# Attention over 16 pairs of batches: the order of all engines' work in a step rearranged, and the maxima transposed in one matmul a half

### What is the reference?

```python
# b=32, T=256 targets and sources, 8 heads of 8 channels
x = x + xattn(_layernorm(x), ctx_2048, Wq, bq, Wk, bk, Wv, bv, Wo, bo)
x = x + ffn(_layernorm(x), w_fc, w_proj)

def xattn(x, c, ...):
    q = rotary(split_heads(Wq @ x + bq)); k = rotary(split_heads(Wk @ c + bk))
    v = split_heads(Wv @ c + bv)
    scores = jnp.einsum('bhtc,bhsc->bhts', q, k) / math.sqrt(8)
    p_attn = jax.nn.softmax(scores, axis=-1)
    out = jnp.einsum('bhts,bhsc->bhtc', p_attn, v)
    return Wo @ merge_heads(out) + bo

def ffn(x, w_fc, w_proj):                      # 256 -> 640 -> 256
    h = jnp.square(jax.nn.relu(x @ ternary(w_fc).T))
    return h @ ternary(w_proj).T
```

### What was edited?

The exponents follow the maxima by 18 heads instead of 20 (`BEHIND`). The eight attention parts of a pair run in two runs of four (slots 15 and 7) instead of four runs of two (slots 11, 15, 3, 7). The maxima of a half are laid out so that both 128-row tiles turn in one transpose of 80 columns (48 in use, the rest zero) where two of 24 columns were. Most other work moves to other slots on TensorE, ScalarE and VectorE, the banks' order follows, and SyncE issues `load_residual` ahead of the store of the second half's maxima.

```diff
@@ -39,6 +39,8 @@
...
 MROWS = ROWS + PARTS
+MAX_TURNED = PARTS * HEADS * TT
+MAX_COLUMNS = (PARTS + 2) * HEADS * TT
 RING = 3
@@ -50,11 +52,16 @@
...
-BEHIND = 4
+BEHIND = 2
 SMALL = [("wo", 5), ("ffn2", 6), ("xT", 5)]
 BANKS = 4
-BESIDE = {0: [("kq", 0)], 4: [("max1", 3), ("hid0", 6)], 6: [("hid1", 6)], 8: [("v", 2)],
-          10: [("raw", 4)], 12: [("max0", 2)], 14: [("back", 4)]}
+BESIDE = {1: [("kq", 0)],
+          3: [("max1", 3)],
+          4: [("hid0", 6)],
+          6: [("hid1", 6)],
+          9: [("v", 2)],
+          10: [("raw", 4)],
+          12: [("max0", 2), ("back", 4)]}
 UNITS = [unit for k in range(G)
@@ -199,10 +206,10 @@
...
-        maxima = sb("maxima", [P, TT, G], F32)
-        max_rest = sb("max_rest", [P, TT, HEADS], F32)
-        max_parts = sb("max_parts", [P, 2, TT, PARTS, HEADS], BF16)
-        max_rows = sb("max_rows", [PARTS * HEADS, 2, T], BF16)
+        maxima = sb("maxima", [P, G, TT], F32)
+        max_rest = sb("max_rest", [P, HEADS, TT], F32)
+        max_parts = sb("max_parts", [P, 2, PARTS + 2, HEADS, TT], BF16)
+        max_rows = sb("max_rows", [MAX_TURNED, 2, P], BF16)
@@ -251,6 +258,7 @@
...
         s_id16 = sem("ident16_made")
+        s_spare = sem("spare_columns_filled")
         s_prep = sem("prep_step")
@@ -460,10 +468,9 @@
...
                     load_ffn_weights()
-                if is_first(s):
                     load_late()
+                load_residual(s.back(3))
                 store_maxima(s.back(3), 1)
-                load_residual(s.back(3))
                 load_rows(s.back(1))
@@ -479,6 +486,7 @@
         def _(pool):
...
             pool.memset(ones16[:], 1.0).then_inc(s_fill, 1)
+            pool.memset(max_parts[:, :, PARTS:PARTS + 2, :, :], 0.0).then_inc(s_spare, 1)
...
             def fill_values(u):
@@ -575,8 +583,8 @@
...
                         act.wait_ge(s_mrow[b][n.back(1).slot], n.back(1).turns(16))
-                    turned = src[:, 0:P].bitcast(BF16)
-                    act.activation(max_rows[:, b, :], turned[0:PARTS * HEADS, :], ACT.Copy).then_inc(s_mk, 1)
+                    turned = src[:, 0:P // 2].bitcast(BF16)
+                    act.activation(max_rows[:, b, :], turned[0:MAX_TURNED, :], ACT.Copy).then_inc(s_mk, 1)
...
             def keep_raw(n):
@@ -660,38 +668,36 @@
...
             def whole_step(s):
-                maxima_of, attending, ending, feeding, leaving = (s.back(d) for d in range(2, 7))
                 for k in range(G):
-                    exp(ending if k < BEHIND else attending, (k - BEHIND) % G)
+                    exp(s.back(4 if k < BEHIND else 3), (k - BEHIND) % G)
                     if k == 1:
                         keep_kq(s)
-                    if k == 2 and isinstance(s.j, int) and s.c == 1:
-                        weight_sum(0)
-                        weight_sum(1)
+                    if k == 2:
+                        if isinstance(s.j, int) and s.c == 1:
+                            weight_sum(0)
+                            weight_sum(1)
+                    if k == 3:
+                        keep_max(s.back(3), 1)
                     if k == 4:
-                        keep_max(attending, 1)
-                    if k == 5:
-                        relu(leaving, 0)
+                        relu(s.back(6), 0)
                     if k == 6:
-                        relu(leaving, 1)
+                        relu(s.back(6), 1)
                     if k == 7:
-                        square(leaving)
+                        square(s.back(6))
                     if k == 8:
-                        keep_raw(ending)
-                        keep_v(maxima_of)
-                    if k == 9:
+                        keep_raw(s.back(4))
+                        keep_v(s.back(2))
+                    if k == 12:
                         high(s)
-                    if k == 10:
+                        keep_max(s.back(2), 0)
+                        norm2(s.back(5))
+                    if k == 13:
+                        keep_attended(s.back(4))
+                        x2_high(s.back(5))
+                    if k == 14:
+                        middle(s)
+                    if k == 15:
                         norm1(s.back(-1))
-                    if k == 12:
-                        keep_max(maxima_of, 0)
-                        norm2(feeding)
-                    if k == 13:
-                        middle(s)
-                    if k == 14:
-                        keep_attended(ending)
-                    if k == 15:
-                        x2_high(feeding)
...
             def step(s):
@@ -790,14 +796,14 @@
...
                     dve.wait_ge(s_sc, n.times(G, k + 1))
-                    dve.tensor_reduce(maxima[:, :, g], max_ps[:, k % 2, :, :], AX_X, ALU.max, negate=True)\
+                    dve.tensor_reduce(maxima[:, g, :], max_ps[:, k % 2, :, :], AX_X, ALU.max, negate=True)\
                         .then_inc(s_mx, 1)
...
             def split_max(n, b, i):
...
                 if n.real:
-                    m = maxima[:, :, b * HEADS:(b + 1) * HEADS]
-                    part = [max_parts[:, b, :, p, :] for p in range(PARTS)]
+                    m = maxima[:, b * HEADS:(b + 1) * HEADS, :]
+                    part = [max_parts[:, b, p, :, :] for p in range(PARTS)]
                     if i:
@@ -878,40 +884,45 @@
...
             def whole_step(s):
-                maxima_of, ending, feeding, leaving = s.back(2), s.back(4), s.back(5), s.back(6)
-                split_max(s.back(3), 1, 0)
-                split_max(s.back(3), 1, 1)
                 for k in range(G):
-                    if k == 8:
-                        split_max(maxima_of, 0, 0)
-                        split_max(maxima_of, 0, 1)
-                    head_max(maxima_of, k)
                     if k == 0:
-                        x2_low(leaving)
                         split_max(s.back(3), 1, 2)
                         split_max(s.back(3), 1, 3)
-                    if k in (2, 3, 6):
-                        ln1(s.back(-1), (2, 3, 6).index(k))
-                    if k in (4, 5, 6, 7):
-                        ln2(feeding, k - 4)
+                    if k == 2:
+                        ln1(s.back(-1), 0)
                     if k == 8:
-                        if is_last(leaving):
-                            hidden_low(leaving)
-                        split_max(maxima_of, 0, 2)
-                        split_max(maxima_of, 0, 3)
+                        split_max(s.back(2), 0, 0)
+                        split_max(s.back(2), 0, 1)
+                        split_max(s.back(2), 0, 2)
+                    if k == 11:
+                        ln2(s.back(5), 4)
+                        divide(s.back(4))
+                    head_max(s.back(2), k)
+                    if k == 5:
+                        ln1(s.back(-1), 1)
+                        ln2(s.back(5), 0)
+                    if k == 6:
+                        ln2(s.back(5), 1)
+                        ln2(s.back(5), 2)
+                    if k == 7:
+                        ln1(s.back(-1), 2)
+                        ln2(s.back(5), 3)
+                        if isinstance(s.j, int) and s.c == 1:
+                            prepare_means()
+                            for i in range(2):
+                                make_ternary(i)
                     if k == 9:
+                        split_max(s.back(2), 0, 3)
+                    if k == 10:
+                        invert(s.back(4))
+                    if k == 13:
+                        finish(s.back(6))
+                    if k == 14:
                         ln1(s.back(-1), 3)
-                    if k == 10:
-                        ln2(feeding, 4)
-                    if k == 7 and isinstance(s.j, int) and s.c == 1:
-                        prepare_means()
-                        for i in range(2):
-                            make_ternary(i)
-                    if k == 11:
-                        invert(ending)
-                        divide(ending)
-                    if k == 13:
-                        finish(leaving)
+                    if k == 15:
+                        x2_low(s.back(5))
+                        split_max(s.back(2), 1, 0)
+                        split_max(s.back(2), 1, 1)
                 if is_first(s):
@@ -1001,14 +1011,13 @@
             def turn_max(n, b, s):
...
                 if n.real:
-                    turned = claim_unit(f"max{b}", s)[:, 0:P].bitcast(BF16)
+                    turned = claim_unit(f"max{b}", s)[:, 0:P // 2].bitcast(BF16)
                     if b == 0 and is_first(n):
                         pe.wait_ge(s_id16, 1)
+                        pe.wait_ge(s_spare, 1)
                     pe.wait_ge(s_mc, n.times(8, 4 * b + 4))
-                    for t in range(TT):
-                        mm = pe.transpose(turned[0:PARTS * HEADS, t * P:(t + 1) * P],
```

(61 more changed lines are left out.)

### What did one profiled run look like?

The page is one execution under the profiler, slowest core; times in us unless marked ns, Lnnn a source line. Parts: engine busy times, 40 slices in busy tenths (PEclk is TensorE's granted clock), DMA queues, the critical chain, the costliest instruction groups (busy, mean ns, idle before and its releaser), DMA issues.

```text
span 343.5 us, 8936 instructions
## 1 busy us (share of the span) xinstructions
PE 310.5 (90%) x2926; PEld 201.2 (59%) x2926; DVE 255.7 (74%) x609; ACT 240.6 (70%) x519; POOL 154.0 (45%) x152
## 2 busy tenths in 40 slices
PE   3277689998999999999999999999999999999865
PEld 1034345555667666766676767676767575756543
DVE  2459866696988887989888888888887888871232
ACT  3412236576879787878888888888888777778731
POOL 3156534252528274827373727373737230303240
PEclk9999955699999999999999999999999999999985
DMA  4754534244453534453444443544343422000000
GB/s 122 211 174 136 176 103 168 67 127 149 134 151 128 154 124 144 127 153 122 149 120 154 123 155 113 166 114 152 115 150 103 147 83 93 18 19 19 17 16 31
DMA packets 30311, 40.57 MB, mean 118 GB/s; under 512 B 3380, under 2 KB 25668, under 8 KB 27972
## 3 DMA queue, kind: packets, MB, share of 16 engines
q1 hardware_dynamic: 29987, 40.06, 38.0%
q10 hardware_dynamic: 288, 0.07, 0.1%
HBM read 27.07 MB, written 8.39 MB: 103 GB/s over the span
## 4 chain that ended last, share of the span: by engine, by line
PE 66%; DMA 10%; SPq 7%; issue 6%; DVE 5%; ACT 4%; POOL 3%; POOLq 0%; ACTq 0%; DVEq 0%
PE att_ps L1054 15%; PE ring_ps L1034 15%; PE max_ps L1022 13%; DMA k_rows<-spread 7%; PE ring_ps L1105 5%; PE small_ps L1120 4%; SPq L426 2%; PE ring_ps L983 2%; PE ring_ps L991 2%; PE small_ps L1086 2%; PE ring_ps L997 2%; SPq L430 2%; PE ring_ps L1073 2%; PE ring_ps L1009 1%; SPq L393 1%
## 5 line engine op out<-in xcount | busy, mean ns | idle before, releaser
L793 DVE TENSOR_REDUCE maxima<-max_ps 128x2 f32<-128x512 f32 x256 | 172.9, 687 | 41.7 <-PE max_ps L1022 37.7
L603 ACT ACTIVATE probs<-ring_ps 128x512 f32<-128x512 f32 x256 | 150.7, 603 | 45.5 <-PE ring_ps L1034 44.8
L1022 PE MATMUL max_ps<-k_rows,q_rows 72*128 72x256 bf16 x512 | 102.5, 283 | 8.7 <-DMA k_rows<-spread 4.3
L1034 PE MATMUL ring_ps<-q_rows,k_rows 75*128 75x256 bf16 x512 | 100.9, 281 | 1.4 <-ACT hid L625 0.6
L1054 PE MATMUL att_ps<-probs,values 128*32 128x256 f32 x1024 | 70.2, 393 | 0.0
L1034 PEld LDWEIGHTS ring_ps<-q_rows,k_rows 75*128 75x128 bf16 x512 | 44.4, 100 | 34.5 <-issue 16.4
L1022 PEld LDWEIGHTS max_ps<-k_rows,q_rows 72*128 72x128 bf16 x512 | 48.0, 101 | 27.0 <-DVE maxima L793 11.6
L321 POOL TENSOR_TENSOR qk_rot<-qk,cos 128x512 f32<-128x512 f32 x15 | 19.1, 1276 | 52.5 <-ACT qk L550 52.5
L1054 PEld LDWEIGHTS att_ps<-probs,values 128*32 128x32 f32 x1024 | 27.1, 110 | 25.5 <-issue 10.0
L495 POOL TENSOR_TENSOR rstd<-var_eps,minus_half 128x1 f32<-128x1 f32 x32 | 19.0, 605 | 47.5 <-DVE var_eps L739 47.4
L343 POOL TENSOR_TENSOR parts<-rest,parts 128x512 bf16<-128x512 f32 x15 | 17.4, 1161 | 39.0 <-ACT parts L616 39.0
(11 more groups left out here) (98 smaller groups left out, 395.7 us busy)
## 6 DMA issues: line engine op xcount, KB each, us to landing
q_rows<-spread SPq DMA_DIRECT2D x48, 192.0 KB
k_rows<-spread SPq DMA_DIRECT2D x48, 192.0 KB
spread<-parts SPq DMA_DIRECT2D x16, 384.0 KB, 3.0
qk_swap<-qk SPq DMA_DIRECT2D x32, 128.0 KB, 2.3
xin<-in_x SPq DMA_DIRECT2D x16, 128.0 KB, 2.7
cin<-in_ctx_in SPq DMA_DIRECT2D x16, 128.0 KB, 5.1
xres<-in_x SPq DMA_DIRECT2D x16, 128.0 KB, 2.1
out_x<-xout SPq DMA_DIRECT2D x16, 128.0 KB, 1.7
```

The costliest lines, as they stand in the source:

```text
L603: act.activation(probs[:, k, :, :], unit(f"exp{k}").rearrange("p (t s) -> p t s", t=TT), ACT.Exp, scale=SCALE)\
L793: dve.tensor_reduce(maxima[:, :, g], max_ps[:, k % 2, :, :], AX_X, ALU.max, negate=True)\
L1022: mm = pe.matmul(max_ps[:, k % 2, t, :], q_rows[0:ROWS, u, g, t * P:(t + 1) * P], k_rows[0:ROWS, u, g, :], start=True, stop=True)
L1034: mm = pe.matmul(dst[:, t * T:(t + 1) * T], k_rows[0:MROWS, u, g, t * P:(t + 1) * P], q_rows[0:MROWS, u, g, :], start=True, stop=True)
```

### What were the times without the change?

| what | before |
|---|---|
| time, median of 3 | 342.6 us (340.16 to 345.25) |
| the profiled execution: time, span | 345.51 us, 343.5 us |
| busy: TensorE, its weight load, VectorE, ScalarE, GpSimd | 90%, 59%, 74%, 70%, 45% of the span |
| busy of the 18 us from 202 us on: TensorE, VectorE, ScalarE, GpSimd | 17.77, 15.13, 14.63, 9.88 us |
| granted TensorE clock: 40 to 58 us, 58 to 76 us, 76 to 310 us, 310 to 343 us | 0.56, 0.78, 1.00, 0.84 of full speed |
| share of the 16 DMA engines, 202 to 220 us | 0.44 |
| largest groups: row maxima (L793), exponents (L603), scores for maxima (L1022), for exponents (L1034), attention (L1054) | 172.9, 150.7, 102.5, 100.9, 70.2 us |

### What was predicted before the run?

TensorE was taken to bound the kernel's middle; 0.9 us of its work plus 0.2 us of waits less 0.1 us gave 1.0 us a step, 16 us over some 15 steps and the end: 326.5 us, range 319 to 335.

### What happened to the run time?

Faster: a run takes 3.9% less time than it did.

The changed kernel took 330.07 us (median of 4 runs, 327.54 to 330.98) against 343.18 us for the kernel before beside it: a ratio of 0.961, 95% interval 0.952 to 0.971. The profiled execution has a span of 329.1 us, before 343.5 us.

The account below looks back on a forecast made before the run.

Parts of the forecast that it names:

- The turning of the maxima: On TensorE, twice a step: one 80-column transpose without a drain takes about 0.08 us instead of 0.31, saving 0.45 us a step.
- Two attention runs fewer: On TensorE: two attention runs a step instead of four, at about 0.24 us a run, save about 0.45 us a step.
- a run's way out: On TensorE, at the end of an attention run: about 0.15 us of the 1.00 us its 16 matmuls take.
- The strongest way to the other side: Long runs starve VectorE and ScalarE by over 1 us a step; no gain, or 345 us; slower by over 2%: 0.04.
- only 0.1 us a step: Loss taken off the step's gain for TensorE waiting on VectorE in the bare slots: 0.1 us a step.
- some 2.7 us of room: VectorE's free time in a step, given as 17.5 us minus about 14.8 us, the reason for a small loss.
- idle 0.6 us at each run: VectorE idles about 0.6 us per four-part run of some 2 us, with only two heads of scores buffered.
- ScalarE's wait for the turned x2: ScalarE, waiting at head 13 for slot 15's turned x2, was named among the engines long runs might starve; no separate size.
- shorter waits for banks and rows: Perhaps 0.2 us a step gained, as the second half's maxima are turned a slot earlier and rows fetched after them.
- the terms for waits: Per step: perhaps 0.2 us gained from banks and rows, 0.1 us lost to TensorE waiting for VectorE.
- The sum: Whole kernel: 1.0 us a step over some 15 steps, plus a little at the end, saves 16 us.
- the two terms of TensorE's work: On TensorE: fewer attention runs and cheaper turning of maxima, about 0.45 us each, together 0.9 us a step.

### Why was the prediction right?

It forecast 326.5 us, 319 to 335, faster by over 2%; measured were 330.07 us and 3.9%. The main cause is about 1 us of TensorE's work a step (17.2 us before, 16.2 after), removed from the engine that sets the pace and not given back in waits: a step takes 16.56 us instead of 17.45. TensorE's work in a step without its waits (start-to-start distances in the timelines, less what exceeds the usual ones; the three rows of 16.7 us are worked out from the others) against the step as measured:

| kernel | work on TensorE, us | step, us | waits, us | time as a ratio to the kernel before |
|---|---|---|---|---|
| before | 17.2 | 17.45 | 0.25 | 1 |
| one transpose a half, old order | 16.7 | 16.87 | 0.2 | 0.985 |
| two attention runs, two transposes, old order | 16.7 | 17.51 | 0.8 | 1.008 |
| new order and one transpose, four runs | 16.7 | 17.51 | 0.8 | 0.991 |
| both (one transpose, two runs), old order | 16.2 | 17.39 | 1.2 | 1.026 |
| all of the change | 16.2 | 16.56 | 0.35 | 0.961 |

- The turning of the maxima was forecast to fall from 0.31 us to 0.08 us. It fell to 0.06 us, and with it alone the kernel took 336.08 us, 1.5% less than the kernel before by the ratio (0.7 to 2.3%), and 0.58 us less a step. This part, over a third of the gain in the ratio and two thirds of that in the step, needs no new order.
- Two attention runs fewer were forecast to save 0.45 us a step; TensorE's timeline shows 0.48 us (4.4 us of attention a step before, 3.9 after). In size the term was right, and so was its estimate of a run's way out, 0.15 us: two parts more lengthen a run by 0.86 us, where a run of two takes 1.00. As a gain it was not free-standing: moved alone in the old order, the parts gave 341.87 us, 0.8% over the kernel before, and with the new turning 347.07 us. Of the two orders it pays only in the new one, 0.95 us a step against the same order with four runs.
- The strongest way to the other side was that the long runs starve VectorE and ScalarE by over 1 us a step and nothing is gained, or the kernel ends at 345 us. That is what the old order does with them: with both edits in it TensorE waited 1.2 us a step, most of it for VectorE, a step took 17.39 us, and the kernel took 347.07 us. The price of the step was right. That the time came to 345 us and more is in part luck: the step is no longer than the 17.45 us before, and the loss of 2.6% beyond that shows in the granted clock (0.943 to 0.960 in the mean of its executions, 0.958 to 0.985 beside it), with 4 us of it in one step of 21.48 us.
- The prediction took only 0.1 us a step for this, because VectorE had some 2.7 us of room in a step. That reason doesn't hold. With both edits in the old order VectorE had 1.9 us of room (busy 62.14 of 70 us from 150 us on, 15.4 of a step's 17.39) and TensorE waited 1.2 us; in the changed kernel it had 0.9 us (15.7 of 16.56) and TensorE waited 0.35 us, 0.1 more than before. VectorE was forecast to idle 0.6 us at each run: with both edits in the old order it was about 0.85 us, in the changed kernel 0.25 us in a whole step. ScalarE's wait for the turned x2 is 0.4 us a step before and after. So the small price was right, but not for the stated reason. Why the new order escapes is shown in part: VectorE's small work was moved behind head 15, into the run, and the slots right behind the runs hold scores alone. Either put back alone left the kernel at 331 us; both put back gave 333.91 us. Of the 0.83 us a step between the two orders these two parts together explain at most 0.48 us; the rest stays open.
- The 0.2 us a step expected from shorter waits for banks and rows did not come as a sum. The wait for rows did go (a step of 17.8 us in turns with 17.2 before; even steps now), but a wait of 0.3 us for VectorE's divide took its place. So the terms for waits, 0.2 us gained and 0.1 us lost, came out as 0.1 us lost.
- The sum was 16 us, the measured gain 13.1 us. The step's gain was taken as 1.0 us and as the same in 15 steps; it was 0.9 us in five steps in the middle. The 13 steps between the first and the fourteenth pair gave 10.0 us, 0.77 each: some steps before were shorter (16.56 us for the second, 17.0 to 17.3 for the last four), and one step of the changed kernel took 17.77 us. In it the swap of q and k landed 4.2 us after its issue instead of the usual 2.3, GpSimd did its list late, and TensorE waited 1.1 us for its `hid_lo`. The rest of the 14.4 us between the two profiled executions lies before and behind these steps, where the granted clock differed too. So the two terms of TensorE's work came out as forecast (0.9 us a step, 1.0 measured), while it is in part luck that the whole came as near as 13.1 to 16 us.

### What carries over to other kernels?

A saving on the bounding engine is real only if the runner-up can still take part in it: count the work that leaves the first engine, then ask where the second one gets its input while the first does something else. Free time of the second engine is no proof that it can: with 1.9 us of it in a step the first engine still waited 1.2 us. Longer runs of one kind save their entries and exits, and here they paid only in an order rebuilt around them, with the other engines' small work beside a run and pure feeding work right behind it as two of its parts; try such a rearrangement as a whole, since its parts one by one can each lose. And read a step by one instruction that runs once in it: the kernels' medians moved by some 5 us from chip to chip and run to run, with the granted clock of the first 80 us among the causes, where the steps at full clock mostly agreed to 0.2 us.

### What did the runs show of the hardware?

A transpose of 80 columns between full-width matmuls costs 0.06 us from start to start, while two of 24 columns cost 0.31 us, of which 0.09 us is a gap in front. The attention's 32-column matmuls have such a gap of 0.10 us in front too, and 0.14 us behind (1.00 us for two parts less the 0.86 us that two further parts add). The Trainium skill, TensorEngine Tiling (Array Packing), section Key Properties, states that a change of tiling mode drains TensorE (what is under way runs out first); the traces agree as far as a gap stands in front of the 32-column and the 24-column matmuls each time, and none between full-width or 80-column matmuls that wait for nothing. Whether the padding to 80 columns or the single matmul makes the larger part was not tried.

VectorE's smallest operations can take over a microsecond. The subtraction of 16 columns that ends a split took 373 ns in the mean from 76 to 256 us before and 732 ns after, though its work is the same:

```profile
L813 DVE TENSOR_TENSOR max_parts<-max_rest,max_parts 128x16 bf16<-128x16 f32 x20 | 7.5, 373 | 0.7
```

```profile
L819 DVE TENSOR_TENSOR max_parts<-max_rest,max_parts 128x16 bf16<-128x16 f32 x22 | 16.1, 732 | 0.4
```

GpSimd's and VectorE's timelines of the changed kernel show what it waits for:

```profile
243.87 0.17 DVE L815 TENSOR_TENSOR max_rest<-maxima,max_parts 128x16 f32<-128x16 f32 x1
244.08 0.17 DVE L817 TENSOR_REDUCE max_parts<-max_rest 128x16 bf16<-128x16 f32 x1
244.21 1.16 POOL L351 TENSOR_TENSOR parts<-rest,parts 128x512 bf16<-128x512 f32 x1 [2.33 <-ACT parts L624]
244.28 1.11 DVE L819 TENSOR_TENSOR max_parts<-max_rest,max_parts 128x16 bf16<-128x16 f32 x1
```

It started 0.07 us after GpSimd's subtraction and ended with it, at 245.4 us; the other two-input operation took 0.17 us while GpSimd was idle, and the reductions of one input are as long in both kernels (170 ns and 158 to 170 ns). The Trainium skill, GPSIMD Engine Reference, section Specifications, says that GpSimd shares its SBUF interfaces with VectorE, in contention with VectorE's instructions of two SBUF inputs; the trace agrees. Over the whole changed kernel, the 24 of the 64 two-input operations of the splits that ran with no large operation of GpSimd beside them took 0.17 to 0.18 us, the other 40 up to 1.18 us. The two such subtractions of a half were 0.36 and 0.26 us longer in the mean than in the kernel before, 1.2 us a step; VectorE's whole busy time a step rose by 0.7 us (59.92 of 70 us before and 66.27 of 70 us after, from 150 us on, times the step: 14.9 and 15.7 us).
